# Routing of each batch moved into the cross-attention's cycles, with a fixed region of sorted rows per expert

## The diff under test

Each expert gets a fixed region of 1792 rows (and so does the null expert), so a token's place is known as soon as the tokens of its own and the earlier batches are counted. Routing of batch b is done in two of the cross-attention's cycles: in cycle b+1 statistics, normalization and transposes (`fresh`), in cycle b+2 logits, softmax, top two, rank, place and the two scatters (`routed`). One more cycle is run at the end. A running total of picks per partition stands in for the sum over earlier batches. After the last batch a table gives each of the 21 tiles its expert and the row it starts at. The array that is cleared at the start has 16128 rows in place of 5376. The next layer's loads are issued three at a time beside expert tiles 2 to 10, and the skewed bias is loaded and masked at the start of the experts rather than ahead of the cross-attention.

```diff
-ROWS = TILES * TILE
+REGION = B * L
+ROWS = (E0 + 1) * REGION
...
-            for b in range(-1, B + 1):
+            for b in range(-1, B + 2):
                 done, now, coming, later = (order[i] if 0 <= i < B else None for i in (b - 1, b, b + 1, b + 2))
-                cycle(now, done, coming, later)
+                fresh, routed = (i if 0 <= i < B else None for i in (b - 1, b - 2))
+                cycle(now, done, coming, later, fresh, routed)
...
             sp.dma_start(sorted_rows[0:ROWS].rearrange("(k p) d -> p k d", p=TILE),
-                         const["blank_rows"].unsqueeze(1).broadcast_to([TILE, TILES, W])).then_inc(f0_cleared, 16)
+                         const["blank_rows"].unsqueeze(1).broadcast_to([TILE, ROWS // TILE, W])).then_inc(f0_cleared, 16)
...
-            for s in two:
-                sp.wait_ge(*ready("c0_x", s, HALF - 1))
-            at = 0
-            for dst in (r0_earlier, r0_later, r0_tiles, r0_upto.rearrange("p a b -> p (a b)"), r0_tile, r0_token):
-                sp.dma_start(dst, const["route"][:, at:at + dst.shape[1]]).then_inc(r0_constants, 16)
-                at += dst.shape[1]
...
-            for dst, src in l1:
-                sp.dma_start(dst, src).then_inc(loaded["l1"], 16)
-            sp.wait_ge(f0_experts_set, 1)
+            skewed = bias_rows.rearrange("h q m -> h (q m)")[:, L - 1:L - 1 + L * (2 * L - 1)]\
+                .rearrange("h (q m) -> q h m", q=L)[:, :, 0:L]
+            sp.wait_ge(f0_experts_set, 2)
...
-                        sp.wait_ge(r0_kept_added, 1)
+                        sp.wait_ge(r0_kept_added, B)
                         sp.dma_start(token_sums[0:B * L].rearrange("(b p) d -> p b d", p=L), X[:]).then_inc(f0_kept_stored, 16)
-                        sp.wait_ge(f0_scattered, 2 * B * 16)
+                        for one in f0_scattered:
+                            sp.wait_ge(one, 32 * HALF)
                     if t >= 4:
                         sp.wait_ge(f0_added[s], 32 * (t // 2 - 1))
-                    sp.dma_start(f0_in[t % 4], sorted_rows[t * TILE:(t + 1) * TILE].rearrange("(h p) d -> p h d", p=128))\
+                    start = sp.value_load(f0_start[:, t:t + 1], min_val=0, max_val=ROWS - TILE)
+                    sp.dma_start(f0_in[t % 4], sorted_rows[bass.ds(start, TILE)].rearrange("(h p) d -> p h d", p=128))\
...
+                if t == 1:
+                    sp.dma_start(relbias[:], skewed).then_inc(relbias_loaded, 16)
+                    sp.wait_ge(slots_zeroed, 3)
+                if 2 <= t < 11:
+                    for dst, src in l1[3 * (t - 2):3 * (t - 1)]:
+                        sp.dma_start(dst, src).then_inc(loaded["l1"], 16)
...
+                    if fresh is not None and p == 8:
+                        if fresh >= 2:
+                            gp.wait_ge(f0_scattered[fresh % 2], 32 * (fresh // 2))
+                        gp.tensor_copy(r0_row[fresh % 2].bitcast(I32)[:, :, D + 1:D + 2],
+                                       r0_token.bitcast(I32)[:, fresh:fresh + 1].unsqueeze(1).broadcast_to([L, 2, 1]))\
+                            .then_inc(r0_tokens_set, 1)
+                        gp.wait_ge(r0_stats, fresh + 1)
+                        gp.tensor_tensor(r0_rs, r0_mv[:, 1:2], power[0:L, 0:1], ALU.pow).then_inc(r0_rstd, 1)
...
+                if routed is not None:
+                    if routed == 0:
+                        gp.wait_ge(f0_cleared, 16)
+                    gp.wait_ge(r0_rows_copied, routed + 1)
+                    gp.wait_ge(r0_gates_set, routed + 1)
+                    gp.wait_ge(r0_tokens_set, routed + 1)
+                    gp.wait_ge(f0_placed, routed + 1)
+                    for k in two:
+                        gp.indirect_dma_start(sorted_rows[:, :], bass.IndirectOffsetOnAxis(
+                            ap=f0_place[routed % 2][:, k:k + 1], axis=0), r0_row[routed % 2][:, k, :], None)\
+                            .then_inc(f0_scattered[routed % 2], 16)
...
-                for b in range(B):
-                    for k in two:
-                        gp.indirect_dma_start(sorted_rows[:, :], bass.IndirectOffsetOnAxis(ap=f0_place[:, k, b:b + 1], axis=0),
-                                              f0_row[k][:, b, :], None).then_inc(f0_scattered, 16)
...
             attention(0, 0)
+            cross0()
+            slots()
             causal()
-            cross0()
-            scatter()
             add_rows()
-            attention(HALF, 2 * HALF)
...
+            def route_stats(b):
+                v.wait_ge(*ready("c0_x", b % 2, b // 2))
+                link(v.bn_stats(r0_st, X[:, b, :]))
+                link(v.bn_aggr(r0_mv, r0_st))
+                v.tensor_scalar(r0_mv[:, 1:2], r0_mv[:, 1:2], LN_EPS, None, ALU.add).then_inc(r0_stats, 1)
+            def route_rows(b):
+                v.wait_ge(r0_rstd, b + 1)
+                if b >= 2:
+                    v.wait_ge(f0_scattered[b % 2], 32 * (b // 2))
+                v.tensor_scalar(r0_row[b % 2][:, 0, 0:D], X[:, b, :], r0_mv[:, 0:1], r0_rs, ALU.subtract, ALU.mult)\
+                    .then_inc(r0_xn_ready, 1)
+            def route_logits(b):
+                v.wait_ge(r0_logit_psum, b + 1)
+                v.tensor_tensor(r0_logits, bank[6][0:L, 0:E0 + 1], r0_b, ALU.add).then_inc(r0_logit_ready, 1)
+                v.wait_ge(r0_logit_ready, b + 1)
+                v.tensor_reduce(r0_neg, r0_logits, AX_X, ALU.max, negate=True).then_inc(r0_shifted, 1)
+            def route_choice(b, h):
+                hot = [r0_hot[:, k, :] for k in two]
+                top, rank = ([ap[:, k:k + 1] for k in two] for ap in (r0_top, r0_rank))
+                if h == 5:
+                    v.wait_ge(r0_exp_ready, b + 1)
+                    link(v.reciprocal(r0_sum, r0_sum))
+                    link(v.tensor_scalar(r0_prob, r0_prob, r0_sum, None, ALU.mult))
+                if h in (6, 8):
+                    k = (h - 6) // 2
+                    link(v.tensor_reduce(top[k], r0_prob, AX_X, ALU.max))
+                    link(v.scalar_tensor_tensor(r0_pick, r0_prob, top[k], rank9[:], ALU.is_ge, ALU.mult))
+                    link(v.tensor_reduce(rank[k], r0_pick, AX_X, ALU.max))
+                if h in (7, 9):
+                    k = (h - 7) // 2
+                    link(v.tensor_scalar(hot[k], rank9[:], rank[k], None, ALU.is_equal))
+                    if k == 0:
+                        link(v.tensor_tensor(r0_prob, r0_prob, hot[0], ALU.subtract))
+                    else:
+                        v.tensor_tensor(r0_picked, hot[0], hot[1], ALU.add).then_inc(r0_picked_ready, 1)
+                if h == 10:
+                    link(v.tensor_tensor(r0_null, r0_top, r0_hot[:, :, E0], ALU.mult))
+                    v.tensor_tensor(r0_row[b % 2][:, :, D], r0_top, r0_null, ALU.subtract).then_inc(r0_gates_set, 1)
+                    link(v.tensor_tensor(r0_kept, r0_null[:, 0:1], r0_null[:, 1:2], ALU.add))
+                if h == 11:
+                    v.scalar_tensor_tensor(X[:, b, :], r0_row[b % 2][:, 0, 0:D], r0_kept, X[:, b, :], ALU.mult, ALU.add)\
+                        .then_inc(r0_kept_added, 1)
+            def route_places(b):
+                v.wait_ge(r0_rank_psum, b + 1)
+                v.tensor_tensor(r0_place, bank[7][0:L, 0:E0 + 1], r0_region, ALU.add).then_inc(r0_rank_read, 1)
+                v.tensor_tensor(r0_total[(b + 1) % 2], r0_total[b % 2], r0_picked, ALU.add)
+                v.wait_ge(r0_rank_read, b + 1)
+                link(v.tensor_tensor(r0_product, r0_hot, r0_place.unsqueeze(1).broadcast_to([L, 2, E0 + 1]), ALU.mult))
+                link(v.tensor_reduce(r0_where, r0_product, AX_X, ALU.add))
+                v.tensor_copy(f0_place[b % 2], r0_where).then_inc(f0_placed, 1)
+            def tile_table():
+                v.wait_ge(r0_count_psum, 1)
+                link(v.tensor_tensor(r0_over, bank[6][0:1, 0:E0].unsqueeze(2).broadcast_to([1, E0, MAX_TILES]),
+                                     r0_tiles.unsqueeze(1).broadcast_to([1, E0, MAX_TILES]), ALU.is_gt))
+                link(v.tensor_reduce(r0_used, r0_over, AX_X, ALU.add))
+                link(v.tensor_tensor(r0_upper, r0_used.unsqueeze(1).broadcast_to([1, E0, E0]), r0_upto, ALU.mult))
+                link(v.tensor_reduce(r0_end, r0_upper, AX_X, ALU.add))
+                link(v.tensor_tensor(r0_past, r0_tile.unsqueeze(2).broadcast_to([1, TILES, E0]),
+                                     r0_end.unsqueeze(1).broadcast_to([1, TILES, E0]), ALU.is_ge))
+                link(v.tensor_reduce(r0_which, r0_past, AX_X, ALU.add))
+                v.tensor_scalar(f0_expert, r0_which, float(E0 - 1), None, ALU.min).then_inc(f0_experts_set, 1)
+                link(v.tensor_scalar(r0_jump, r0_used, float(-TILE), float(REGION), ALU.mult, ALU.add))
+                link(v.tensor_tensor(r0_jumps, r0_past, r0_jump.unsqueeze(1).broadcast_to([1, TILES, E0]), ALU.mult))
```

(144 more changed lines are left out.)

155 lines of the change are left out of this document (30 added, 125 removed).

## The computation

```python
logits = x @ router_w + router_b            # x is the normalized token, E + 1 = 9 columns
probs = jax.nn.softmax(logits, axis=-1)
top_v, top_i = jax.lax.top_k(probs, 2)
gates = jnp.sum(jax.nn.one_hot(top_i, E + 1, dtype=x.dtype) * top_v[..., None], axis=-2)
h = jax.nn.gelu(jnp.einsum('btd,edf->ebtf', x, w1), approximate=False)
y = jnp.einsum('ebtf,efd->ebtd', h, w2)     # F = 1024
out = jnp.einsum('bte,ebtd->btd', gates[..., :E], y) + gates[..., E:] * x
```

## Baseline

| | |
|---|---|
| time, median of 3 (lowest, highest) | 2487.13 us (2483.59, 2488.01) |
| profiled execution, own time / span | 2481.85 us / 2480.0 us |
| PE, DVE, ACT, POOL busy in the span | 87%, 54%, 49%, 32% |
| mean granted TensorE clock | 0.952 |
| clearing of `sorted_rows`, 5418 KB | 32.5 us to landing |
| store of X to `token_sums`, 1792 KB | 16.9 us to landing |
| one expert weight load, 1024 KB | 5.1 us to landing |
| one tile of sorted rows, 258 KB | 5.1 us to landing |

### One profiled run, no edit

One profiled execution on the slowest core, in us unless ns is written; L12 is line 12 of the kernel. 1 busy time (PEld: TensorE's weight loads), 2 busy tenths in 40 slices (PEclk: granted clock), 3 DMA queues, 4 the chain that ended last, 5 costly groups with the idle time before them and its releaser, 6 DMA issues.

```text
span 2480.0 us, 45321 instructions
## 1 busy us (share of the span) xinstructions
PE 2153.6 (87%) x14858; PEld 1478.5 (60%) x14858; DVE 1347.9 (54%) x4359; ACT 1222.2 (49%) x4238; POOL 795.4 (32%) x709
## 2 busy tenths in 40 slices
PE   5884899999999999999841999977876999999898
PEld 3553677777777777777531888865554555554343
DVE  3665455555555555565451000007884767676576
ACT  4773555555555555555410221116773767767211
POOL 2334655555544555554025121223332000000000
PEclk9997899999999999999955999998998999999899
DMA  9100000000000000000017666640000000000000
GB/s 227 26 0 15 8 8 8 8 8 8 8 8 8 8 8 8 9 7 1 1 26 215 196 182 191 180 113 1 0 0 26 15 18 12 19 12 1 6 11 13
DMA packets 83608, 100.46 MB, mean 41 GB/s; under 512 B 10402, under 2 KB 76292, under 8 KB 83204
## 3 DMA queue, kind: packets, MB, share of 16 engines
q1 hardware_dynamic: 75876, 89.32, 12.2%
q0 software_dynamic: 7584, 9.21, 2.2%
HBM read 84.04 MB, written 20.02 MB: 42 GB/s over the span
## 4 chain that ended last, share of the span: by engine, by line
PE 61%; issue 22%; DVE 6%; ACT 5%; POOL 3%; DMA 1%; DVEq 0%; SPq 0%; POOLq 0%; ACTq 0%
PE bank L1797 17%; PE bank L1663 10%; PE bank L1950 6%; PE bank L1963 6%; PE bank L1823 5%; PE bank L1886 5%; PE bank L2100 5%; ACT arena L1450 3%; PE bank L1753 2%; PE bank L1809 2%; DVE arena L870 2%; POOL sorted_rows L777 1%; PE bank L1842 1%; PE bank L1676 1%; PE bank L2122 1%
## 5 line engine op out<-in xcount | busy, mean ns | idle before, releaser
L1663 PE MATMUL bank<-ident,arena 112*122 112x112 f32 (+5 forms) x3172 | 427.9, 269 | 231.7 <-DMA arena<-sorted_rows 53.8
L1663 PEld LDWEIGHTS bank<-ident,arena 112*122 112x122 f32 (+5 forms) x3172 | 350.0, 140 | 378.2 <-issue 155.1
L1509 ACT ACTIVATE arena<-arena 112x488 f32<-112x488 f32 x256 | 180.7, 706 | 346.6 <-DVE arena L1056 346.6
L1604 ACT ACTIVATE arena<-bank,arena 125x112 f32<-125x112 f32 x768 | 264.3, 393 | 122.7 <-DVE arena L1310 122.6
L1797 PE MATMUL bank<-c_rounded 128*122 128x512 f32 x768 | 291.2, 409 | 7.3 <-DVE X L1098 7.3
L714 POOL TENSOR_TENSOR arena<-arena,power 122x8 f32<-122x8 f32 (+1 forms) x160 | 262.0, 1637 | 109.0 <-DVE arena L1077 105.9
L1056 DVE CUSTOM_DVE_ANT_0 arena<-bank,arena 112x488 f32<-112x488 f32 x256 | 169.3, 661 | 192.2 <-PE bank L1823 191.7
L1084 DVE COPY arena<-bank 122x448 f32<-122x448 f32 x256 | 160.4, 627 | 189.9 <-PE bank L1663 189.2
L1450 ACT ACTIVATE arena<-arena 112x112 f32<-112x112 f32 x512 | 192.6, 381 | 78.8 <-DVE arena L870 78.8
L669 POOL TENSOR_TENSOR arena<-arena 112x448 f32<-112x448 f32 x128 | 120.5, 941 | 257.7 <-DVE arena L878 257.6
L1227 DVE TENSOR_SCALAR arena<-bank,arena 128x256 f32<-128x256 f32 x42 | 18.4, 481 | 328.4 <-PE bank L1963 328.4
(11 more groups left out here) (220 smaller groups left out, 4073.6 us busy)
## 6 DMA issues: line engine op xcount, KB each, us to landing
arena<-in_L_ffn_w SPq DMA_DIRECT2D x42, 1024.0 KB, 5.1
arena<-in_ctx SPq DMA_DIRECT2D x32, 375.0 KB
sorted_rows<-const_blank_rows SPq DMA_DIRECT2D x1, 5418.0 KB, 32.5
arena<-sorted_rows SPq DMA_DIRECT2D x21, 258.0 KB, 5.1
weights<-in_L_xattn_Wkv SPq DMA_DIRECT2D x1, 2048.0 KB, 13.8
weights<-in_L_ffn_We SPq DMA_DIRECT2D x2, 1024.0 KB
X<-in_x SPq DMA_DIRECT2D x1, 1792.0 KB, 10.0
token_sums<-X SPq DMA_DIRECT2D x1, 1792.0 KB, 16.9
```

What stands on the lines that cost most here:

```text
L1509: act.activation(c0_P[h % 2], c0_P[h % 2], ACT.Exp, bias=c0_neg[s][:, h:h + 1], scale=-1.0, accum_out=c0_sum[s][:, h:h + 1]).then_inc(sems ...
L1604: ins = act.activation(c1_P[c][:, j, g * L:(g + 1) * L], bank[u % 4][0:CTR, g * L:(g + 1) * L], ACT.Exp, bias=c1_neg[:, c, at:at + 1], acc ...
L1663: return pe.transpose(dst, src, ident[0:rows, 0:rows])
```

## A guess before measuring

The prediction took TensorE to bound the cross-attention, with a 110.5 us serial part behind it where TensorE has almost nothing to do. Sum: 2487 - 68 (gap) + 27 (cycles) + 1 (clearing and loads) = 2447 us, range 2418 to 2476.

## Measured

The kernel now needs 3.0% less time.

The changed kernel takes 2411.07 us (median of 4 runs, 2409.80 to 2412.09) against 2485.36 us (median of 4, 2481.46 to 2488.01): ratio 0.9695, 95% interval 0.9678 to 0.9712, 74 us faster. The forecast was 2447 us with a range down to 2418. The profiled executions are 72.0 us apart (2480.0 and 2408.0), and in them the difference lies here. The stage ends are the start of the residual addition that closes a batch of the first cross-attention (L1098 before, L1174 after), of the first expert matmul and of the last one. The steady cycle is the mean of the twelve full cycles, from the second to the fourteenth of these additions.

A forecast was written before the change was run, and what follows sets the result against it.

The forecast's parts named there:

- the price of a cycle: First cross-attention's 16 full cycles: routing moved into them costs 1.7 us a cycle in all, 27 us.
- VectorE fits by average: Cross-attention cycles: some 27 small linked VectorE operations, near 168 ns each, about 5 us a cycle, fit by average.
- The fear of delayed heads: Cross-attention cycles: linked VectorE operations delay single heads; at worst over 4.3 us a cycle, near 2495 us; slower 0.07.
- what is left of the gap: Last output matmuls to first expert matmuls: 110.5 us shrink to 42 (about 7, 9, 6 and 20), saving 68.
- 41 us for 30 scatters: Gap before the experts: all scatters but the last batch's two leave it, about 41 us for 30.
- the move of the loads: Next layer's loads fit beside the experts at about 60% DMA; 1 us for this and the longer clearing.
- the experts and the clearing: Longer clearing of sorted rows hides behind first attention, next layer's loads fit beside experts; 1 us for both.

## Afterwards

### Why the forecast went the right way and fell short of the size

**The main cause.** The change took 78.6 us out of the stretch between the last residual addition of the first cross-attention and the first expert matmul (110.4 to 31.9 us) and paid 12.6 us for it in the sixteen batches' cycles (863.5 to 876.1 us from the first to the sixteenth residual addition). In that stretch the router loop, the choice over all batches, 32 scatters issued one by one and the next layer's loads had stood serially or side by side; one batch's short chain, a table and one landing are left. By runs, 25.0 us of it go when thirty of the 32 scatters are left out of the kernel before (110.4 to 85.4 us), and 22.4 come back when only the next layer's loads and the bias are put ahead of the experts again in the changed kernel (31.9 to 54.3 us). The 31.1 us between 85.4 and 54.3 are the router loop and the choice over all batches; that is a difference of two kernels, not a run of its own. The direction, and that this trade decides, was forecast; both sizes were missed on the same side, which put the forecast of 2447 us 36 us too high, outside its range. Of these 36 us, 14 are the cycles, 11 the gap, 7 a stretch that the change doesn't touch, and the rest mostly that the forecast started from a median of 2487 us and the profiled execution of the kernel before took 2481.85.

**Step that failed: the price of a cycle.** 1.7 us a cycle was set down, 1.2 us of TensorE and 0.5 us of stalls. It is 0.88 us, and there is no stall worth naming: TensorE was busy 688.52 of 700 us in full cycles before and 688.50 after. Its ten added instructions cost about 0.09 us each, though in the full cycles the trace gives each a length of 208 to 259 ns, so that their lengths overlap. The forecast had priced them by the 318 ns that such a matmul took in the gap before, with TensorE's clock at half; the same row had 12.8 us busy for 64 of them, 0.2 us each, even there. Issuing the ten twice made the cycle 0.98 us longer, and leaving three of them out made it 0.26 us shorter, with VectorE's work unchanged in both. This term was 14 us too high (27 against 12.6).

**Right in kind, but by luck of the margin: VectorE fits by average.** The forecast put some 27 linked operations, 5 us, on VectorE in each cycle and held that they fit by average but delay single heads. They took VectorE from 35.2 to 41.3 of 61.3 us, 6.0 us (1.6 of them is one addition held up by GpSimd, see the last section). That it had room was true, but not much: 14 more such operations (3.3 us) lengthened the cycle by 0.19 us, 28 more by 1.98 us, and only then did TensorE's busy time in 700 us of full cycles fall, from 688.50 to 673.16 us. Nothing that the forecast named tells that the margin would be enough. The fear of delayed heads was sound one size further on, not here.

**Step that failed: what is left of the gap.** 42 us were put down, 31.9 measured (32.0 from the end of the last output matmuls, from which the terms run): finishing batch 14 and normalizing batch 15, 7 us forecast, 5.1 measured; logits, choice and place of batch 15, 9 against 7.4; table with scatter and landing, 6 against 4.9, as the scatters and their landing run beside the table and the queue's next issues; first weight, store of X and first sorted rows, 20 against 14.6 (2.8 of issue, 9.85 to the landing, 1.9 for transposes and their copy). The last is the largest miss. The forecast had taken the store of X at the 16.9 us of before, where scatters and the next layer's weights were under way beside it; in the changed kernel, beside expert weights and sorted rows, it took 10.5. The page of the changed kernel:

```profile
token_sums<-X SPq DMA_DIRECT2D x1, 1792.0 KB, 10.5
```

The sorted rows still queue: 9.85 us for 258 KB that land in 4.5 us as a median. The Trainium skill, in "DMA: Bandwidth & Descriptors", section "Issuing engines are not separate DMA queues", says that DMAs run on the same 16 engines and interleave whoever issued them. The trace of the kernel before agrees: GpSimd's scatters took 5.6 to 6.3 us to landing while SyncE's expert weight and store of X were under way (eight of them, issued from 1313 to 1322 us), and 2.6 to 2.8 us when issued behind 1334 us, when both had landed. In the changed kernel the 258 KB tile landed 0.7 us after the 1792 KB store that had been issued 1.4 us ahead of it.

**Not said, and needed for the sum: two paths ran side by side.** The forecast took 41 us for 30 scatters away as if they were the gap's only long path; its 42 us, added up from what stays, hold only with the loads gone as well. In the kernel before with just the last batch's two scatters, the gap shrank by 25.0 us only, since the 27 loads of the next layer, the first weight and the store of X were ready to stand in the scatters' place. In the changed kernel with those loads (and the bias) put back ahead of the experts, the gap grew by 22.4 us to 54.3. So the move of the loads, which the forecast had treated as a side matter that costs nothing, carries 22 of the 78.6 us; the scatters' early issue is worth more than 25 us only with it.

**Right: the experts and the clearing.** The next layer's loads beside the tiles cost next to nothing. In 140 us of full tiles DMA rose from a share of 0.64 to 0.79 with TensorE busy 139.90 of 140 us (140.00 before), and first to last expert matmul took 303.0 against 302.5 us. The clearing grew from 32.5 to 97.3 us to landing and delayed nothing: the first batch of the cross-attention was closed at 381.3 us in the changed kernel and at 381.2 before.

**Not foreseen: 6.7 us behind the experts.** No instruction differs there, and the changed kernel took 815.7 against 822.4 us. TensorE stood at its lower clock for 55.6 us of this stretch, against 66.2 us. In windows that start equally far behind the last expert matmul, before and after (the last column but two is the granted clock):

```profile
2300.00:2400.00 100.00, 86.02 (x266) 38.98 (x264) 65.02 (x199) 17.64 (x68) 5.49 (x10) 0.88 0.03 8
```
```profile
2234.60:2334.60 100.00, 87.70 (x257) 39.69 (x258) 68.72 (x209) 15.19 (x51) 6.02 (x11) 0.91 0.03 10
```

By the starts of the same VectorE instructions, 2.7 of the 6.7 us come about in the first 67 us, with 20.5 us at the lower clock in place of 23.9, and 3.2 between 630 and 674 us, with 17.1 in place of 23.9 (in the windows above). The other 0.8 us trickle in between, where the time at the lower clock is the same. Why the clock fell for less time isn't shown. Three other kernels built on the changed one took 818.0 to 818.5 us here, and two 821.5 and 825.7; each is one execution, and those of the kernel before span 2479.21 to 2487.95 us. So the 6.7 us can't be counted on as the change's own.

### What to carry to other kernels

Before an operation is taken out of a serial gap, list every queue that runs beside it: what the gap gives up is the distance to the second longest path, and here it took the scatters, the router's work and the order of the loads together to get 79 us; the scatters alone gave 25. Work moved under a bound engine is here priced by that engine's added instructions at their spacing in a full pipeline (0.09 us), not by their length (0.2 to 0.3 us). The other engine, with a third of its 61.3 us cycle idle, took 3.3 us more of short linked operations for 0.2 us, and 6.6 us more at a cost of 2 us a cycle. A landing time read while other transfers run is no price for the same transfer alone.

### What the runs showed of the hardware

**VectorE held by GpSimd.** The running total of picks, an addition of 112x9, took 0.16 us for the last four batches and 1.79 to 1.80 us for the twelve before them, each time beside the same GpSimd subtraction. Two entries of the timeline of a full cycle (start us, us, engine, line):

```profile
1026.23 2.27 POOL L694 TENSOR_TENSOR c_rounded<-arena,c_rounded_weights 128x974 fp32r<-128x974 f32 x1 [15.71 <-DVE c_rounded_weights L1009]
...
1026.73 1.80 DVE L1079 TENSOR_TENSOR relbias<-relbias 112x9 f32<-112x9 f32 x1
```

It ends at 1028.53, with GpSimd's subtraction at 1028.50; in all twelve the two ends lie within 0.04 us. The same is seen in the gap, on the path: the last operation of the tile table, on 1x21 elements, beside GpSimd's clearing of the next layer's slots. A like operation on 1x21 elements took 0.17 us just ahead of it, with no clearing under way.

```profile
1271.66 0.17 DVE L1096 TENSOR_SCALAR arena<-arena 1x21 int32<-1x21 f32 x1
...
1272.75 1.86 POOL L809 MEMSET weights<- 128x1024 f32 x2
1272.85 1.79 DVE L1102 TENSOR_SCALAR arena<-arena 1x21 int32<-1x21 f32 x1
```

The Trainium skill, in "SBUF — State Buffer", section "Who interferes with whom", says that VectorE and GpSimd share a pair of SBUF ports: a VectorE instruction with two SBUF inputs contends with a GpSimd instruction that reads SBUF, one in a 2-port mode contends with GpSimd too, and the later of the two is held until the other ends. The addition agrees with it. The operation on 1x21 elements was held through both of two clearings of 0.97 us, the second of which starts 0.07 us before the first ends; that it ran in a 2-port mode the trace doesn't show. By an estimate from these rows (1.79 less 0.17), clearing the slots later might take some 1.6 us out of the gap; that wasn't tried.

**Equal instructions, unequal time.** Behind the last expert matmul all kernels run the same instructions. The time of that stretch went, by and large, with the time TensorE stood at the lower of its two clocks (1.2 GHz) in it, by the granted clock in the traces, one execution of each kernel:

| kernel | at the lower clock, us | stretch, us |
|---|---|---|
| changed | 55.6 | 815.7 |
| next layer's loads first | 58.8 | 818.5 |
| TensorE's routing twice | 58.8 | 818.0 |
| part of TensorE's routing left out | 58.9 | 818.3 |
| before | 66.2 | 822.4 |
| VectorE's operations three times | 69.3 | 821.5 |
| before, with two scatters | 69.6 | 823.2 |
| VectorE's operations twice | 73.2 | 825.7 |

It isn't all: with VectorE's operations three times the lower clock stood 3.1 us longer than in the kernel before, and the stretch was 0.9 us shorter. Whether an execution or a kernel decides it, one trace of each can't tell. Differences of up to 10 us, 0.4% of the kernel, can thus come from a stretch that a change doesn't touch; a comparison by stage marks is surer than one by totals.
